# A new order of calls on TensorE, VectorE, ScalarE and GpSimd in a fused two-layer kernel

**Profile.** How to read it: one execution, slowest core, us unless ns; L and a number is a source line. 1 busy time by engine, 2 the same in 40 slices (tenths; PEclk the granted TensorE clock), 3 DMA queues, 4 the chain that set the end, 5 groups by cost and what they waited for, 6 DMA issues and landing times. The chain is left out here.

```text
span 191.6 us, 2901 instructions
## 1 busy us (share of the span) xinstructions
PE 173.9 (91%) x957; PEld 138.4 (72%) x957; DVE 143.6 (75%) x371; ACT 125.0 (65%) x207; POOL 69.9 (36%) x65
## 2 busy tenths in 40 slices
PE   7779796999999999999999999999899999999940
PEld 7447483768977788898888899877678785586930
DVE  0699999999999997679979986767480674813561
ACT  3895924964838588648886561476886579885720
POOL 1020002650330572525173650352457245375520
PEclk9999999999999999999999999999999999999995
DMA  4879400210000001000000000000001000001102
GB/s 118 255 188 422 202 2 12 71 55 3 0 0 0 5 14 41 0 0 3 0 0 2 3 0 0 0 0 3 0 2 56 5 0 0 0 18 37 55 3 58
DMA packets 6704, 7.83 MB, mean 41 GB/s; under 512 B 544, under 2 KB 5664, under 8 KB 6432
## 3 DMA queue, kind: packets, MB, share of 16 engines
q1 hardware_dynamic: 6688, 7.63, 12.3%
HBM read 6.58 MB, written 1.05 MB: 40 GB/s over the span
## 5 line engine op out<-in xcount | busy, mean ns | idle before, releaser
L878 DVE TENSOR_TENSOR_SCAN state<-rep_bank,keep 128x256 f32<-128x256 f32 x62 | 38.6, 671 | 0.0
L347 POOL TENSOR_TENSOR rstd<-varied,power 128x4 f32<-128x4 f32 x15 | 16.0, 1065 | 57.1 <-DVE varied L937 57.1
L1335 PEld LDWEIGHTS y_bank<-attend_pack,read 128*128 128x128 f32 x256 | 31.4, 192 | 4.5 <-issue 2.6
L1335 PE MATMUL y_bank<-attend_pack,read 128*128 128x128 f32 x256 | 32.8, 276 | 0.7 <-DVE read L888 0.3
L585 ACT ACTIVATE hid_even_high<-c_bank,scales_pack 128x512 fp32r<-128x512 f32 x15 | 10.3, 690 | 17.8 <-PE c_bank L1430 17.8
L356 POOL TENSOR_TENSOR hid_odd_low<-hid,hid_odd_high 128x512 fp32r<-128x512 f32 x12 | 15.9, 1323 | 15.2 <-ACT hid L591 15.1
L591 ACT ACTIVATE hid<-c_bank,scales_pack 128x512 f32<-128x512 f32 x31 | 21.2, 685 | 0.0
L888 DVE TENSOR_TENSOR read<-state,query 128x512 f32<-128x512 f32 x28 | 20.7, 750 | 0.0
L1430 PE MATMUL c_bank<-hid_even_high,hidden_rounded 128*128 128x512 f32 x64 | 19.2, 411 | 0.5 <-ACT gate L574 0.5
L1430 PE MATMUL c_bank<-hid_even_low,hidden_rounded 128*128 128x512 f32 x64 | 18.7, 398 | 0.0
L1430 PE MATMUL c_bank<-hid_odd_low,hidden_rounded 128*128 128x512 f32 (+1 forms) x64 | 18.1, 391 | 0.4 <-DVE hid_odd_low L1033 0.4
(11 more groups left out here) (195 smaller groups left out, 362.0 us busy)
## 6 DMA issues: line engine op xcount, KB each, us to landing
hidden_pack<-hidden SPq DMA_DIRECT2D x2, 1024.0 KB, 10.1
xt<-x_tok SPq DMA_DIRECT2D x4, 256.0 KB, 2.7
xT_lent<-x_chan SPq DMA_DIRECT2D x3, 256.0 KB, 4.8
mlp_pack<-mlp SPq DMA_DIRECT2D x1, 768.0 KB, 7.1
out<-xT_lent SPq DMA_DIRECT2D x3, 256.0 KB, 2.3
attend_pack<-attend SPq DMA_DIRECT2D x1, 640.0 KB, 4.5
metric_pack<-metric SPq DMA_DIRECT2D x1, 448.0 KB, 5.7
xT_lent<-x_chan SPq DMA_DIRECT2D x2, 128.0 KB, 2.6
```

Of the source, the lines that this page charges most:

```text
L347: nc.gpsimd.tensor_tensor(rstd[n][:], varied[n][:], power[:], ALU.pow).then_inc(ln_rstd[n], 1)
L878: ins = nc.vector.tensor_tensor_scan(state[:, e % STATES, at], rep_bank[e % 2][:, at], keep[:, a * T + s * SEQ:a * T + (s + 1) * SEQ], 0.0 ...
L1335: ins = nc.tensor.matmul(y1_bank[:, tile(j)], read[:, e % READS, tile(j)], out_w_rep_sb[:, e, :], start=(e == 0 and j == 0), stop=False, s ...
```

**Timings so far.**

- time, median of 3 runs: 192.94 us (192.36 to 193.81)
- span of the profiled execution: 191.6 us
- TensorE matmul, busy: 173.9 us (91%) x957
- TensorE weight load, busy (overlaps): 138.4 us (72%)
- VectorE, busy: 143.6 us (75%) x371
- ScalarE, busy: 125.0 us (65%) x207
- GpSimd, busy: 69.9 us (36%) x65
- all DMA: 7.83 MB, mean 41 GB/s

**Task.**

```python
def linear_attention(x):              # 16 heads of 8 channels, keys as gates
    v, q = split(x @ vq_w.T, 2)
    k = sigmoid(x @ key_w.T + key_b)
    upd = (1 - k)[..., :, None] * v[..., None, :]
    kv = scan(a1 * a2, b1 * a2 + b2)  # along the 256 tokens, 8 x 8 states for each head
    return einsum('nthd,nthde->nthe', q, kv) @ out_w.T + out_b

def expert(x):                        # one of 8 weights, chosen by argmax
    idx = argmax(log_softmax(logits) + gumbel(u))
    return x @ W[idx] + b[idx]

def metric_attention(x):              # no softmax: (P M P^T) P for each head
    proj = x @ projection
    return ((proj @ metric) @ proj.T @ proj) @ mixer_w.T + mixer_b

def mlp(h):                           # ternary weights, 128 -> 512 -> 512 -> 512 -> 128
    h = silu(lin(h, w1)) * lin(h, w2)
    h = gelu(lin(h, h1))
    h = gelu(lin(h, h2))
    return lin(h, w3)

x = layernorm(x + linear_attention(x))
x = layernorm(x + expert(x))
x = layernorm(x + metric_attention(x))
x = layernorm(x + mlp(x))
```

**Modification.** Only the lists of calls at the end of the four engines' blocks are in another order. Each call keeps its instructions, its waits on semaphores, its banks of PSUM and its buffers, and each list has the same calls as before. On TensorE the point at which the two forms of the MLP (with rounded or with exact weights) branch comes after `attend(1, 6)`, where it came after `attend(2, 2)`. The first matmul of the first group's MLP is `gate_of(0, 0)`; it reads `x3T`, whose low part `low_x3(0)` makes. The diff, cut to its core:

```diff
@@ GpSimd @@
             read_state(1, 2)
             inverse_std(1, 0)
             read_state(1, 5)
-            read_state(2, 2)
             inverse_std(2, 0)
             inverse_std(0, 1)
+            read_state(2, 2)
             low_product(0, 0)
+            low_product(0, 1)
+            attend_residual(2)
             inverse_std(1, 1)
             read_state(2, 5)
-            low_product(0, 1)
-            attend_residual(2)
             low_gelu(0, 1, 0)
             low_gelu(0, 1, 1)
             low_gelu(0, 1, 2)
...
@@ ScalarE @@
 
             sigmoid_table()
-            cast_rows(0)
             first_value(0)
             first_keep(0)
             first_value(1)
             first_high(0)
+            cast_rows(0)
...
+            copy_proj_metric()
             projected(10)
-            move_x1(0)
             silu_table(1)
-            round_weights(1)
-            high_values(2, 0)
+            sum_low_halves(2)
             norm_out(1, 0)
             move_x2(0)
+            high_values(2, 0)
             move_heads(0)
+            high_values(2, 1)
             projected(11)
-            high_values(2, 1)
             move_mixed(0)
-            sum_low_halves(2)
-            round_weights(2)
+            round_weights(1)
...
@@ VectorE @@
+            read_state(1, 1)
             value_steps(2)
-            scan(1, 3)
-            read_state(1, 1)
-            read_state(1, 3)
-            scan(1, 4)
             norm_sum(1, 0)
             norm_stats(1, 0)
             norm_moments(1, 0)
             norm_varied(1, 0)
+            scan(1, 3)
+            norm_shift(1, 0)
+            scan(1, 4)
+            read_state(1, 3)
+            direct_product(1)
+            read_state(1, 4)
             scan(1, 5)
-            norm_shift(1, 0)
             scan(1, 6)
+            low_values(2, 0)
+            mask_gram(0)
             scan(1, 7)
-            read_state(1, 4)
-            direct_product(1)
-            low_values(2, 0)
+            scan(2, 0)
+            residual_of_metric(0)
             read_state(1, 6)
-            scan(2, 0)
-            mask_gram(0)
             read_state(1, 7)
+            norm_sum(2, 0)
+            top_remainder()
+            norm_stats(2, 0)
+            rounding_flag()
+            norm_moments(2, 0)
+            norm_varied(2, 0)
             scan(2, 1)
+            norm_shift(2, 0)
             read_state(2, 0)
-            residual_of_metric(0)
+            norm_sum(0, 1)
+            direct_product(2)
+            read_state(2, 1)
+            norm_stats(0, 1)
+            low_x3(0)
+            norm_moments(0, 1)
+            norm_varied(0, 1)
             scan(2, 2)
-            read_state(2, 1)
-            norm_sum(2, 0)
-            norm_stats(2, 0)
-            norm_moments(2, 0)
-            top_remainder()
-            norm_varied(2, 0)
-            norm_sum(0, 1)
-            rounding_flag()
-            norm_stats(0, 1)
-            norm_shift(2, 0)
-            norm_moments(0, 1)
-            low_values(2, 1)
-            norm_varied(0, 1)
-            direct_product(2)
-            scan(2, 3)
             norm_shift(0, 1)
-            low_x3(0)
-            scan(2, 4)
-            read_state(2, 3)
-            read_state(2, 4)
             product(0, 0)
             product(0, 1)
+            scan(2, 3)
+            product(0, 2)
+            low_values(2, 1)
+            product(0, 3)
+            value_steps(3)
+            low_product(0, 2)
+            low_product(0, 3)
             norm_sum(1, 1)
             norm_stats(1, 1)
+            read_state(2, 3)
             norm_moments(1, 1)
             norm_varied(1, 1)
+            scan(2, 4)
+            norm_shift(1, 1)
             scan(2, 5)
-            norm_shift(1, 1)
-            product(0, 2)
+            low_values(3, 0)
+            read_state(2, 4)
             scan(2, 6)
...
+            norm_sum(3, 2)
             product(3, 1)
             product(3, 2)
             product(3, 3)
             low_product(3, 2)
             low_product(3, 3)
-            norm_sum(3, 2)
             norm_stats(3, 2)
-            low_gelu(3, 1, 3)
             norm_moments(3, 2)
             norm_varied(3, 2)
             norm_out(3, 2)
+            low_gelu(3, 1, 3)
             low_gelu(3, 2, 2)
             low_gelu_last(0)
...
@@ TensorE @@
                 replicate(1, 6)
-                attend(1, 2)
-                replicate(1, 7)
                 transposes(0, 1)
                 attend(1, 3)
                 heads_of(0)
+                attend(1, 4)
+                gram_of(0)
+                replicate(1, 7)
+                flag_sum()
+                mix(0)
                 replicate(2, 0)
+                sum_query(2)
+                through_metric(0)
                 replicate(2, 1)
-                gram_of(0)
-                attend(1, 4)
-                mix(0)
+                replicate(2, 2)
+                metric_out(0)
                 attend(1, 5)
-                through_metric(0)
-                replicate(2, 2)
                 attend(1, 6)
-                metric_out(0)
+
+            def with_weights(form):
+                exact[0] = form
                 attend(1, 7)
                 attend_direct(1)
-                flag_sum()
-                sum_query(2)
+                replicate(2, 3)
+                transposes(0, 2)
                 attend(2, 0)
-                replicate(2, 3)
                 attend(2, 1)
+                gate_of(0, 0)
+                gate_of(0, 1)
+                up_of(0, 0)
+                up_of(0, 1)
+                gate_of(0, 2)
+                gate_of(0, 3)
+                up_of(0, 2)
+                up_of(0, 3)
+                transposes(1, 0)
+                attend(2, 2)
+                sum_query(3)
                 replicate(2, 4)
-                transposes(0, 2)
-                attend(2, 2)
-
-            def with_weights(form):
-
-
-                exact[0] = form
-                gate_of(0, 0)
-                up_of(0, 0)
-                transposes(1, 0)
-                gate_of(0, 1)
-                up_of(0, 1)
                 routed(1)
+                hidden(0, 1, 0)
...
                 narrow_early(0)
                 narrow_late(0)
                 narrow_early(1)
+                turn_back_last(0)
                 narrow_late(1)
-                turn_back_last(0)
                 turn_back_last(1)
```

More of the change, by code:

```diff
@@ L412, in _ @@
             low_gelu(1, 2, 1)
+            centre_last(0)
             inverse_std(1, 3)
@@ L420, in _ @@
             low_gelu(2, 1, 2)
+            low_gelu(2, 2, 0)
+            inverse_std(3, 0)
             inverse_std(2, 3)
-            low_gelu(2, 2, 0)
             low_gelu(2, 2, 1)
+            scale_last(0)
+            centre_last(1)
             inverse_std(3, 1)
-            centre_last(1)
             low_product(3, 0)
             low_product(3, 1)
+            scale_last(1)
+            inverse_std(3, 2)
             low_gelu(3, 1, 0)
-            scale_last(1)
             low_gelu(3, 1, 1)
             low_gelu(3, 1, 2)
-            inverse_std(3, 2)
             low_gelu(3, 2, 0)
@@ L628, in _ @@
             routing(3)
+            first_query()
             projected(3)
@@ L692, in _ @@
             whole_gelu(0, 2, 3)
+            high_x3(1)
+            narrow_out(0)
+            move_x1(2)
             silu(1, 0)
-            narrow_out(0)
+            silu(1, 1)
+            silu(1, 2)
+            silu(1, 3)
             high_product(1, 0)
-            silu(1, 1)
-            move_x1(2)
-            silu(1, 2)
+            keep_residual(1)
+            move_x2(2)
             high_product(1, 1)
             high_product(1, 2)
-            silu(1, 3)
+            move_heads(2)
             high_product(1, 3)
+            move_mixed(2)
             high_gelu(1, 1, 0)
@@ L726, in _ @@
             narrow_out(1)
+            high_product(2, 0)
             silu(2, 1)
@@ L755, in _ @@
             high_x3(3)
+            narrow_out(2)
             silu(3, 0)
-            narrow_out(2)
+            silu(3, 1)
             high_product(3, 0)
-            silu(3, 1)
             silu(3, 2)
+            silu(3, 3)
             high_product(3, 1)
-            silu(3, 3)
             high_product(3, 2)
@@ L1050, in _ @@
             route_on(0)
+            read_state(0, 0)
             read_state(0, 1)
             scan(0, 4)
-            route_on(1)
-            read_state(0, 2)
+            scan(0, 5)
+            read_state(0, 2)
+            read_state(0, 3)
+            read_state(0, 4)
+            read_state(0, 5)
+            route_on(1)
+            scan(0, 6)
+            scan(0, 7)
+            read_state(0, 6)
+            read_state(0, 7)
+            value_steps(1)
             route_on(2)
-            read_state(0, 3)
-            value_steps(1)
+            direct_product(0)
             route_on(3)
-            read_state(0, 4)
-            scan(0, 5)
```

(215 more changed lines are left out.)

101 lines of the change are left out of this document (45 added, 56 removed).

**After the run.** Change in run time: +7.0%.

| | before | after |
|---|---|---|
| time, median (before with one more run) | 193.05 us (192.36 to 193.81) | 206.34 us (206.19 to 206.55) |
| ratio to before | | 1.0699 (95% interval 1.0665 to 1.0733) |
| span of the profiled execution | 191.6 us | 204.6 us |
| TensorE matmul, busy | 173.9 us | 178.4 us |
| VectorE, busy | 143.6 us x371 | 158.6 us x371 |

A forecast was written before the change was run, and what follows sets the result against it. VectorE was taken to bound the kernel to about 60 us, TensorE from then on. 192.9 - 2.6 (gaps closed) - 0.2 (end) + 0.8 (new waits) = 190.9 us, range 188.2 to 194.0 us.

The forecast's parts named there:

- What bounds the kernel before: Whole kernel before: VectorE sets the pace from about 8 to 60 us, then TensorE, with no idle time at all.
- The first MLP's input comes 3.9 us sooner: Low half of x3T, made at 58.58 us: fewer VectorE calls stand ahead of it, some 3.9 us less.
- 2.6 us of gaps close: TensorE up to 60 us: 3.9 us sooner input, less about 1.3 us of work moved later, closes 2.6 us.
- 0.2 us at the end: Kernel end: first half's turning back goes ahead of the second half's last matmuls, perhaps 0.2 us saved.
- 0.8 us of new waits: TensorE's full part: MLP products and low parts line up behind other scans and norm calls, costing 0.8 us.
- The rival in the prediction: MLP of groups 0 and 1: late inputs lose 5 us, giving 195.1 us; slower by over 1% had chance 0.18.

**Why the prediction was wrong.**

The main cause of the 13.3 us: in the new order many more of VectorE's instructions meet a GpSimd operation that reads SBUF, and stand still until it has ended. Their extra durations grew from 6.4 us (7 instructions) to 20.6 us (25 instructions). With GpSimd's large operations replaced by about equally long ones that read hardly any SBUF, the new order took 191.19 us instead of 206.34 us, and the old order 193.85 us, no less than the 193.77 us that it took beside it with its whole work.

- **What bounds the kernel before: right.** VectorE up to 60 us, TensorE behind it, was the reading. ("No idle time at all" held up to 120 us; from 160 to 180 us TensorE had 1.3 of 20 us idle.) It also tells why the delays cost so much: in the new order VectorE had 19.74 and 19.56 of 20 us busy in the two stretches from 60 to 100 us, so the delays made it the limit for 40 us more, and later TensorE's transposes waited 5.7 us for delayed norm tiles.
- **The first MLP's input comes 3.9 us sooner: right as a count of calls, not reached in the kernel.** Its low half was made at 57.19 us after against 58.58 us before, 1.4 us sooner. Ahead of it the kernel after had 1.25 us of extra durations, and VectorE waited 0.70 us for TensorE at 54.60 us, a wait that the kernel before didn't have. With GpSimd off SBUF the new order made it at 55.49 us. That is 3.1 us ahead of the old order's 58.58 us, which had no extra durations up to there.
- **2.6 us of gaps close, 0.2 us at the end, 0.8 us of new waits, in sum 2.0 us less: near the mark for the order by itself, as a sum.** With GpSimd off SBUF in both, the new order was 2.7 us faster, give or take 1.5 us. No run measured the three terms one by one, and the first rests on the 3.9 us that were not reached, so part of this agreement can be luck.
- **The step that failed: every call of VectorE was priced at its duration in the trace of before, wherever it stands.** The 0.8 us for new waits counted calls behind calls and nothing for what GpSimd does at the same moment. That term measured some 15 us: 15.2 us is what the new order gives back when GpSimd is off SBUF. By place, freeing GpSimd's calls up to the first group's MLP gave 5.4 us, and freeing the later ones 9.0 us.
- **The rival in the prediction named too small a loss for another reason.** It had VectorE, ScalarE and GpSimd reach several inputs of the MLP late, by four or five lengths of a scan, and gave 195.1 us. Lists that wait for each other were not what cost: the same lists took 191.19 us once GpSimd was off SBUF.

Eleven of the 25 meetings lie in five places that begin in the same way, and the lists show it. The power on GpSimd that gives a norm its scale releases both engines: VectorE's norm output waits for it, and GpSimd's next call stands behind it. If that call is ready, it starts 0.06 to 0.07 us ahead of VectorE, and VectorE's first tile takes 1.3 us instead of 0.34 us. Further tiles of the same norm then meet GpSimd's next operations. In the new order this happened at 107.4, 124.8, 132.8, 165.8 and 182.7 us, in the old one at 153.1 us:

```profile
153.00 2.57 POOL L356 TENSOR_TENSOR hid_even_low<-hid,hid_even_high 128x512 fp32r<-128x512 f32 x2
153.07 3.10 DVE L957 TENSOR_SCALAR normed_lent<-normed_lent,moments,rstd 128x128 f32<-128x128 f32 x4 [0.84 <-POOL rstd L347]
```

Making GpSimd wait for the norm output in six such places, with all of its work kept, brought the new order from 206.34 to 200.06 us. Another source is that both engines do their shares of the low parts side by side: at 65 us two of VectorE's took 3.45 us where 1.3 us are usual, and TensorE, which needed the second one, waited 1.18 us for it.

The trace of before held the warning: 7 of VectorE's instructions were 0.4 to 1.1 us too long there, such as two of the four norm tiles above, which took 3.10 us together instead of 1.1 us. They cost nothing there (the old order didn't gain by being rid of them). A mean of 464 ns in a group of 16 hides them.

The Trainium skill, SBUF — State Buffer, section "Who interferes with whom", states that a VectorE instruction with two SBUF inputs contends with a GpSimd instruction that reads SBUF, that one in a 2-port mode contends with GpSimd too, and that whoever issues first keeps the shared ports for its whole instruction while the other fully blocks. On what contends the traces agree: the two-input subtraction took up to 1.77 us instead of 0.69 us, each time ending behind GpSimd's operation, and the product with an input in PSUM kept its 0.75 us. The norm tile, with one large SBUF input, took 1.3 us instead of 0.34 us; which mode it ran in no row shows. By that rule the durations of before could not be carried over. In two points the measurements differ from it. A GpSimd power does not hold VectorE for its whole instruction: in the run with 40 added powers, 16 of VectorE's norm tiles and 11 of its operations with both inputs in SBUF started during a power, more than 0.1 us ahead of its end, and none was lengthened. And by the start times of the profile it isn't always the second that is held: at 126.30, 134.26 and 144.05 us (kernel after) and at 176.99 us (kernel before) a norm tile started 0.02 to 0.07 us ahead of GpSimd's operation and still ended behind it. The last of them (kernel before), where the first of the three tiles took 1.43 us:

```profile
176.99 1.95 DVE L957 TENSOR_SCALAR xT_lent<-xT_lent,moments,rstd 128x128 f32<-128x128 f32 x3
177.05 1.29 POOL L356 TENSOR_TENSOR hid_even_low<-hid,hid_even_high 128x512 fp32r<-128x512 f32 x1 [0.35 <-ACT hid L591]
```

Not every us that VectorE stood still reached the end. Freeing the early part took away 7.0 us of extra durations and gave 5.4 us, freeing the late part 13.6 and 9.0 us, each give or take 1.9 us. Two norm tiles near 125 us show how it is lost: rid of their 2.0 us, VectorE waited 2.20 us for ScalarE at its next call, where it had waited 0.21 us. What stays open is a full account call by call, and what decides which engine is held when both start within 0.1 us.

**What to carry to other kernels.**

Before a new order of calls is priced, mark each VectorE operation that has both inputs in SBUF or is a norm output from SBUF to SBUF, and ask what GpSimd does at that moment: here a meeting cost up to 1.1 us, three times a norm tile's own 0.34 us, and 25 of them turned a gain of about 2.7 us into a loss of 13.3 us. Look at the longest instruction of a group beside its mean. Where one GpSimd instruction releases both a VectorE operation and GpSimd's own next large one, GpSimd started first by 0.06 to 0.07 us in all five places here and VectorE was held; if VectorE's is the urgent one, let GpSimd wait for it (6.3 us less here).

**What the runs showed of the hardware that was not expected.**

A GpSimd operation that reads little doesn't hold VectorE for as long as it runs. The power of 128x4 elements takes 1.0 us, but a VectorE multiplication with two SBUF inputs that started 0.47 us into it took its usual 0.68 us (kernel after):

```profile
90.10 1.01 POOL L347 TENSOR_TENSOR rstd<-varied,power 128x4 f32<-128x4 f32 x1 [6.99 <-DVE varied L937]
```

```profile
90.57 0.68 DVE L888 TENSOR_TENSOR read<-state,query 128x512 f32<-128x512 f32 x1
91.17 1.26 DVE L943 SCALAR_TENSOR_TENSOR shift<-moments,rstd 128x4 f32<-128x4 f32 x1
```

With 40 such powers in place of the large operations the extra durations on VectorE were 0.3 us in all, from one meeting, and that with an operation of 128x128. The last line shows the other side: an instruction of four elements a partition, usually 0.15 us, took 1.26 us, since a low part of GpSimd had started at 91.08 us. So a tiny operation can be delayed by 1.1 us, as much as a large one.
